# A fused two-layer transformer block on 8 cores: three engines instead of two make the 0/1 spreading matrices, and GpSimd's preparations are reordered

**Trace summary.** The page is one execution under the profiler, slowest core; times in us unless marked ns, Lnnn a source line. Parts: engine busy times, 40 slices in busy tenths (PEclk is TensorE's granted clock), DMA queues, the critical chain, the costliest instruction groups (busy, mean ns, idle before and its releaser), DMA issues.

```text
span 88.5 us, 2067 instructions; the slowest of 8 cores (87.2 to 88.5 us)
## 1 busy us (share of the span) xinstructions
PE 73.5 (83%) x540; PEld 46.7 (53%) x540; DVE 58.4 (66%) x182; ACT 48.1 (54%) x105; POOL 37.0 (42%) x54
## 2 busy tenths in 40 slices
PE   2996666991299859899999699999999699697980
PEld 1342534970256536555545256553679477495770
DVE  3856385798035657999887841562952998985770
ACT  0649557796042627966876666885434444512510
POOL 5954009999970000028999991306000324000000
PEclk9999999999555899999999999999999999999999
DMA  0999980324201890000000000000000000002001
GB/s 5 193 214 268 274 218 7 109 76 118 63 4 11 165 174 10 2 7 6 2 0 2 7 2 0 2 4 7 0 0 0 0 4 0 0 4 62 4 0 59
DMA packets 3451, 4.61 MB, mean 52 GB/s; under 512 B 376, under 2 KB 2712, under 8 KB 3432
## 3 DMA queue, kind: packets, MB, share of 16 engines
q1 hardware_dynamic: 3008, 3.95, 17.7%
q10 hardware_dynamic: 432, 0.53, 2.9%
HBM read 3.40 MB, written 1.05 MB: 50 GB/s over the span
## 4 chain that ended last, share of the span: by engine, by line
PE 62%; ACT 9%; DVE 8%; issue 7%; DMA 5%; POOL 4%; DVEq 1%; ACTq 1%; POOLq 0%
PE pv_bank L1014 10%; PE score_bank L974 9%; PE max_bank L962 8%; DMA spread_base<-spread_in 5%; PE score_bank L898 5%; ACT spread L514 3%; PE turn_max_bank L998 3%; PE max_bank L843 3%; POOL spread L482 2%; ACT k_stack L557 2%; PE max_bank L1119 2%; PE max_bank L1064 2%; POOL parts L492 1%; PE pv_bank L914 1%; ACT parts L524 1%
## 5 line engine op out<-in xcount | busy, mean ns | idle before, releaser
L703 DVE TENSOR_REDUCE neg_max<-max_bank 128x2 f32<-128x512 f32 x32 | 21.5, 687 | 8.7 <-PE max_bank L962 8.6
L585 ACT ACTIVATE probs<-score_bank 128x512 f32<-128x512 f32 x32 | 17.9, 590 | 6.6 <-PE score_bank L974 6.5
L962 PE MATMUL max_bank<-k_stack,q_stack 128*128 128x256 bf16 x64 | 14.7, 288 | 0.1
L974 PE MATMUL score_bank<-q_stack,k_stack 128*128 128x256 bf16 x64 | 13.5, 273 | 0.1
L482 POOL TENSOR_SCALAR spread<-spread_base 128x768 bf16<-128x768 bf16 x4 | 8.8, 2208 | 4.1 <-DVE parts L673 4.1
L1014 PE MATMUL pv_bank<-probs,v_hat 128*32 128x256 f32 x128 | 10.0, 390 | 0.2 <-issue 0.2
L962 PEld LDWEIGHTS max_bank<-k_stack,q_stack 128*128 128x128 bf16 x64 | 6.4, 102 | 5.5 <-issue 3.8
L1022 PE MATMUL max_bank<-blank 128*128 128x512 bf16 x22 | 7.1, 482 | 1.6 <-DVE blank L624 1.6
L974 PEld LDWEIGHTS score_bank<-q_stack,k_stack 128*128 128x128 bf16 x64 | 5.8, 98 | 2.2 <-issue 1.5
L898 PE MATMUL score_bank<-parts,spread 128*128 128x256 bf16 x36 | 6.2, 322 | 0.7 <-ACT k_stack L555 0.7
L424 POOL TENSOR_TENSOR rstd_f<-var_eps_f,half_pow 128x2 f32<-128x2 f32 x2 | 1.4, 712 | 12.0 <-DVE var_eps_f L644 12.0
(11 more groups left out here) (229 smaller groups left out, 152.4 us busy)
## 6 DMA issues: line engine op xcount, KB each, us to landing
w_sb<-w SPq DMA_DIRECT2D x1, 904.0 KB, 5.5
w_sb<-w SPq DMA_DIRECT2D x1, 512.0 KB, 6.9
qk_parts<-parts SPq DMA_DIRECT2D x2, 192.0 KB, 2.9
k_stack<-qk_parts SPq DMA_DIRECT2D x2, 192.0 KB, 4.7
q_stack<-qk_parts SPq DMA_DIRECT2D x2, 192.0 KB, 5.3
w_sb<-w ACTq DMA_DIRECT2D x1, 258.0 KB, 5.9
x_sb<-x SPq DMA_DIRECT2D x2, 128.0 KB, 3.3
xT_sb<-xT SPq DMA_DIRECT2D x1, 256.0 KB, 7.0
```

The costliest lines, as they stand in the source:

```text
L585: nc.scalar.activation(probs[:, e % PROBS_RING, :], score_bank[e % RING][:, :], ACT.Exp, scale=SCALE).then_inc(exp_done, 1)
L703: nc.vector.tensor_reduce(neg_max[:, m // GROUP, :, m % GROUP], max_bank[m % RING][:, :].rearrange("p (t s) -> p t s", t=TT), AX.X, ALU.ma ...
L962: return nc.tensor.matmul(out_cols, q_stack[n][:, j, tile_of(t)], k_stack[n][:, half, j, :], start=True, stop=True)
L974: return nc.tensor.matmul(score_bank[e % RING][:, tile_of(t, S)], k_stack[n][:, half, j, tile_of(t)], q_stack[n][:, j, :], start=True, sto ...
```

**Old kernel.**

| what | us |
|---|---|
| median of 3 runs (lowest to highest) | 90.35 (89.9 to 90.61) |
| the profiled execution's own time | 90.08 |
| its span on the slowest core (all: 87.2 to 88.5) | 88.5 |
| busy: TensorE, VectorE, ScalarE, GpSimd | 73.5, 58.4, 48.1, 37.0 |
| TensorE's transposes of sequence 0's normalised x | 7.37 to 7.75 |
| GpSimd's low parts of sequence 1 | 21.80 to 23.10 |
| SyncE's last read of sequence 1's stack: issue, median to landing | 28.81, 5.3 |
| first product of the steady stretch of maxima and scores | 33.15 |
| TensorE busy between 35.5 and 60 | 23.56 of 24.50 |

**Computes.**

```python
x = L0_attn_x                                  # 16 x 256 x 128, float32
x = x + softmax_attention(layernorm(x))        # 16 heads of 8, biases bq, bk, bv, bp
x = x + ffn0(layernorm(x))                     # x @ weight.T + pooled(x) @ disha
x = x + linear_attention(layernorm(x))         # elu(q)+1, elu(k)+1, biases
x = x + ffn1(layernorm(x))                     # ternary weights, low-rank part, relu squared

def _L0_ffn_ref(x, weight, disha):
    result = jnp.einsum('bsd,od->bso', x, weight)
    r = disha.shape[0]
    pooled = x.reshape(*x.shape[:-1], x.shape[-1] // r, r).sum(axis=-2)
    return result + pooled @ disha
```

**Patch.** ScalarE makes matrices 0 to 2 (two of them ahead of its copy of sequence 0's xnT and one behind it), VectorE 3 to 5, and GpSimd 6 and 7; before, ScalarE made 0 to 3, all ahead of that copy, and GpSimd 4 to 7. GpSimd's weight sums come directly behind its matrices and ahead of sequence 1's low parts; the sums of x and bp are a stage of their own, later. ScalarE's middle parts of sequence 1 come ahead of its eviction of the second k chunk. TensorE waits for the makers of each chunk's matrices.

```diff
--- before.py
+++ after.py
@@ -62,7 +62,9 @@
 CHUNK = 2
 CHUNKS = PAIRS // CHUNK
 SPREAD_COLS = 2 * 3 * P
-SPREADS_BY_ACT = 4
+SPREADS_BY_ACT = range(0, 3)
+SPREADS_BY_DVE = range(3, 6)
+SPREADS_BY_POOL = range(6, 8)
 
 
 W1 = {"q": 0, "k": 128, "v": 256, "bv": 384, "bq": 512, "bk": 513, "bp": 514, "bc": 515}
@@ -85,9 +87,9 @@
 
 
 
-BESIDE = [("high", 1), ("spread_q", 1), ("spread_k", 1), ("middle", 1), ("v", 0), ("spread_q", 2), ("spread_k", 2), ("pooled", 0), ("consts", 0),
-          ("centre", 0), ("stack", 1), ("spread_q", 3), ("spread_k", 3), ("v", 1), ("centre", 1), ("lowrank", 0), ("scales", 0)]
-BESIDE_AT = (0, 0, 1, 2, 3, 4, 5, 5, 5, 6, 9, 8, 9, 11, 10, 12, 18)
+BESIDE = [("high", 1), ("spread_q", 1), ("middle", 1), ("spread_k", 1), ("v", 0), ("spread_q", 2), ("spread_k", 2), ("consts", 0),
+          ("centre", 0), ("stack", 1), ("spread_q", 3), ("spread_k", 3), ("v", 1), ("centre", 1), ("lowrank", 0), ("scales", 0), ("x_bp", 0)]
+BESIDE_AT = (0, 0, 1, 1, 3, 4, 5, 5, 6, 9, 8, 9, 11, 10, 12, 18, 2)
 PREP = [("fc_raw", 0), ("fc_raw", 1), ("proj_turn", 0), ("proj_turn", 1), ("centre_fc", 0), ("centre_fc", 1)]
 PREP_AT = (45.5, 49.0, 51.0, 52.0, 52.0, 53.5)
 TAIL0_AT = (31.5, 32.5, 33.5, 34, 36, 39, 41, 43, 44, 45, 47.5, 50.5, 53.5, 53.5, 55.5, 56.5, 57.5,
@@ -101,8 +103,8 @@
 
     last = N * H
     steps = [(None, None, [(name, n)]) for name, n in
-             [("warm_up", 0), ("stats", 0), ("apply", 0), ("fill", 2), ("turned", 0), ("stats", 1), ("qk", 0), ("apply", 1), ("fill", 2), ("high", 0),
-              ("middle", 0), ("turned", 1), ("spread_q", 0), ("spread_k", 0), ("qk", 1)]]
+             [("warm_up", 0), ("stats", 0), ("apply", 0), ("fill", 2), ("make_spread", 0), ("turned", 0), ("stats", 1), ("make_spread", 1), ("qk", 0), ("apply", 1), ("fill", 2),
+              ("high", 0), ("middle", 0), ("turned", 1), ("spread_q", 0), ("make_spread", 2), ("spread_k", 0), ("qk", 1), ("pooled", 0)]]
     core = last + LAG
     timed = [(BESIDE_AT, BESIDE), (PREP_AT, PREP), (TAIL0_AT, [(name, 0) for name in TAIL[1:]])]
     for s in range(core + len(PV_AFTER) + len(TAIL)):
@@ -261,7 +263,7 @@
         ln_var = {t: sem(f"ln_var_{t}") for t in norms}
         ln_rstd = {t: sem(f"ln_rstd_{t}") for t in norms}
         xn_done, xn_turned, xnT_done = sem("xn_done"), sem("xn_turned"), sem("xnT_done")
-        spread_base_in, spread_by_act, spread_by_pool = sem("spread_base_in"), sem("spread_by_act"), sem("spread_by_pool")
+        spread_base_in, spread_by_act, spread_by_dve, spread_by_pool = sem("spread_base_in"), sem("spread_by_act"), sem("spread_by_dve"), sem("spread_by_pool")
         spread_q_mm, spread_k_mm, q_first, q_spread, k_spread = sem("spread_q_mm"), sem("spread_k_mm"), sem("q_first"), sem("q_spread"), sem("k_spread")
         q_mm, k_mm, v_mm, v_done = sem("q_mm"), sem("k_mm"), sem("v_mm"), sem("v_done")
         part_hi, part_rest, part_mid, part_lo = sem("part_hi"), sem("part_rest"), sem("part_mid"), sem("part_lo")
@@ -424,7 +426,7 @@
                     pool.tensor_tensor(rstd[t][n][:, :], var_eps[t][n][:, :], half_pow[:, :], ALU.pow).then_inc(ln_rstd[t], 1)
                 return stage
 
-            def pooled():
+            def pooled(_):
 
                 pool.wait_ge(w2_in, 16)
                 pool.tensor_tensor(w2c("ffn"), w2c("ffn"), w2c("disha"), ALU.add).then_inc(pooled_done, 1)
@@ -452,7 +454,7 @@
                     pool.wait_ge(tern_signs, 2 * (HC + m))
                     pool.tensor_tensor(tern[:, m, :], tern_pos[:, m, :], tern_neg[:, m, :], ALU.subtract).then_inc(tern_done, 1)
 
-            def x_plus_bp():
+            def x_plus_bp(_):
 
                 for n in per_seq:
                     pool.wait_ge(x_in[n], 16)
@@ -474,32 +476,27 @@
                     pool.wait_ge(xn_done, TT)
                     ones_beside_v(n)
 
-            def make_spread():
-
-                pool.wait_ge(part_lo, 2)
-                pool.wait_ge(spread_base_in, 16)
-                for j in range(SPREADS_BY_ACT, PAIRS):
-                    pool.tensor_scalar(spread[:, j].rearrange("p a b c -> p (a b c)"), spread_base[:, 0:SPREAD_COLS], pair_mask(j), None,
-                                       ALU.mult).then_inc(spread_by_pool, 1)
+            def make_spread(i):
+
+                if i == 2:
+                    pool.wait_ge(part_lo, 2)
+                    pool.wait_ge(spread_base_in, 16)
+                    for j in SPREADS_BY_POOL:
+                        pool.tensor_scalar(spread[:, j].rearrange("p a b c -> p (a b c)"), spread_base[:, 0:SPREAD_COLS], pair_mask(j), None,
+                                           ALU.mult).then_inc(spread_by_pool, 1)
 
             def low_part(n):
 
-                if n == 0:
-                    make_spread()
-                else:
+                if n == 1:
                     for a in range(2):
                         pool.wait_ge(part_mid, 2 * n + a + 1)
                         pool.tensor_tensor(parts[n][:, a, 2, :], rest[n][:, a, :], parts[n][:, a, 1, :], ALU.subtract).then_inc(part_lo, 1)
 
-            def add_weights(_):
-                pooled()
-                x_plus_bp()
-
             def ternary_weights(_):
                 scales()
                 ternary()
 
-            run_plan(stages={"stats": inv_std("a0"), "apply": apply, "middle": low_part, "pooled": add_weights,
+            run_plan(stages={"stats": inv_std("a0"), "apply": apply, "middle": low_part, "make_spread": make_spread, "pooled": pooled, "x_bp": x_plus_bp,
                              "scales": ternary_weights, "x1": inv_std("f0"), "x2turn": x2turn})
 
         @block.scalar
@@ -509,10 +506,14 @@
             act.dma_start(w1_sb[:, :], w1).then_inc(w1_in, 16)
             act.wait_ge(consts_made, 2)
             nc.scalar.activation(table_probe[:, :], minus_one[:, :], ACT.Exp).then_inc(table_in, 1)
-            act.wait_ge(spread_base_in, 16)
-            for j in range(SPREADS_BY_ACT):
-                nc.scalar.activation(spread[:, j].rearrange("p a b c -> p (a b c)"), spread_base[:, 0:SPREAD_COLS], ACT.Copy,
-                                     scale=pair_mask(j)).then_inc(spread_by_act, 1)
+
+            def make_spread(i):
+
+                if i < 2:
+                    act.wait_ge(spread_base_in, 16)
+                    for j in SPREADS_BY_ACT[2:] if i else SPREADS_BY_ACT[0:2]:
+                        nc.scalar.activation(spread[:, j].rearrange("p a b c -> p (a b c)"), spread_base[:, 0:SPREAD_COLS], ACT.Copy,
+                                             scale=pair_mask(j)).then_inc(spread_by_act, 1)
 
             def consts(_):
 
@@ -614,7 +615,7 @@
                 return stage
 
             run_plan(core=core,
-                     stages={"turned": turned, "high": high_part, "middle": middle_part, "spread_q": spread_q, "spread_k": spread_k, "consts": consts, "centre": centre, "lowrank": lowrank, "fc_raw": fc_raw_stage,
+                     stages={"make_spread": make_spread, "turned": turned, "high": high_part, "middle": middle_part, "spread_q": spread_q, "spread_k": spread_k, "consts": consts, "centre": centre, "lowrank": lowrank, "fc_raw": fc_raw_stage,
                              "proj_turn": proj_turn, "centre_fc": centre_fc, "send_max": send_max, "yT": yT_copy, "x2turn": x2turn,
                              "elu": elu, "state": state, "y1turn": y1turn, "relu2_0": relu2(0), "relu2_1": relu2(1)})
 
@@ -657,6 +658,14 @@
                 for t in range(TT):
                     nc.vector.tensor_scalar(xn[n][:, t, :], x_sb[n][:, t, :], mv["a0"][n][:, t, 0:1], rstd["a0"][n][:, t:t + 1],
                                             ALU.subtract, ALU.mult).then_inc(xn_done, 1)
+
+            def make_spread(i):
+
+                if i > 0:
+                    dve.wait_ge(spread_base_in, 16)
+                    for j in SPREADS_BY_DVE[0:1] if i == 1 else SPREADS_BY_DVE[1:]:
+                        nc.vector.tensor_scalar(spread[:, j].rearrange("p a b c -> p (a b c)"), spread_base[:, 0:SPREAD_COLS], pair_mask(j), None,
+                                                ALU.mult).then_inc(spread_by_dve, 1)
 
             def high_part(n):
 
@@ -832,7 +841,8 @@
                                                    x3[n][:, t, :], ALU.mult, ALU.add).then_inc(x4_done, 1)
 
             run_plan(core=core,
-                     stages={"stats": stats_a0, "apply": apply, "high": high_part, "middle": low_part, "spread_q": spread_q, "v": v, "scales": scales,
+                     stages={"stats": stats_a0, "apply": apply, "make_spread": make_spread, "high": high_part, "middle": low_part,
+                             "spread_q": spread_q, "v": v, "scales": scales,
                              "round_max": round_max, "rest_max": rest_max, "yraw": yraw, "yscale": yscale,
                              "x1": x1_stage, "x2": x2_stage, "elu": elu, "state": state, "y1scale": y1scale, "x3": x3_stage,
```

(9 more changed lines are left out.)

**Effect.**

| what | before, us | after, us |
|---|---|---|
| median of 4 runs (lowest to highest) | 90.23 (89.9 to 90.61) | 85.77 (85.42 to 86.14) |
| span of the slowest core (all cores) | 88.5 (87.2 to 88.5) | 84.2 (83.0 to 84.2) |
| mean granted clock, by core | 0.961 to 0.981 | 1.000 on all |
| centring product starts, by core | 23.48 to 23.95 | 19.05 to 19.92 |
| first score product starts, by core | 32.18 to 33.49 | 27.38 to 28.26 |

What follows compares the result with a forecast made beforehand. The opening was taken as bound by one chain through GpSimd, whose matrices delay the weight sum. Terms 3.5 + 1.8 + 1.2 - 0.7 - 0.5 gave about 5.3 us, 5.0 kept: 85.3 us, between 83.9 and 87.3.

Steps and rivals of the forecast that it cites:

- The main term: Opening: GpSimd makes two matrices, not four, before the weight sum; TensorE's wait before the centring product, about 3.5 us, goes.
- The centring product near 20 us: Opening: weight sum near 18 us, low parts near 19, TensorE going straight on to the centring product near 20.
- The clock: After the centring wait: without the idle stretch the clock stays full; 1.5 to 2 us gained, 1.8 in the sum.
- The front: Kernel start: with two matrices ahead instead of four, ScalarE's first xnT copy starts about 1.2 us earlier.
- VectorE's matrices: Opening: three matrices mostly in VectorE's gaps, about 0.8 us each, may push the first maximum; 0.5 us off the sum.
- The middle copy: Opening, ScalarE: sequence 1's middle copy now precedes a k_stack eviction and gives back 0.7 us.
- The loop and the tail: After the opening: both should shift whole, as TensorE is busy 23.6 of 24.5 us there.
- The other side: Opening: VectorE's and GpSimd's matrices slow each other, stall and half clock return, time 91.5 us; slower given 0.02.

**Why the prediction was right: GpSimd's two matrices fewer, with some terms mis-sized.**

The forecast was 85.3 us, 5.0 less than before; measured were 85.77, 4.5 less. From slowest core to slowest core the span fell by 4.3 us: 0.4 up to the first q product, 3.5 from there to the centring product, 1.4 from there to the first score product, less 0.9 in front of sequence 1. The main term was right. The others missed in both directions, and that their errors nearly cancelled in the sum is luck.

**The main cause holds.** I had said that TensorE stood still for 3.5 us because GpSimd made four 0/1 matrices at 2.2 us each ahead of the weight sum of the centring product. With only the makers changed (ScalarE 3, VectorE 3, GpSimd 2) and the order left as it was, the kernel took 86.05 us, 0.9529 of the time before, and the full change beside it took 85.88 us, 0.953. So the new makers are the whole gain, and the new order adds nothing measurable to it. GpSimd's two matrices fewer are the larger part of it: with the new order and four matrices on ScalarE, the kernel took 88.63 us (0.985) when GpSimd made the other four, and 86.64 us (0.960) when VectorE made two of these. With GpSimd's four the weight sum ended at 22.49 us and TensorE still waited 2.03 us. The smaller part, 0.6 to 0.8 us, is ScalarE's earlier copy of xnT, told below. The new order alone gave 1.5%; it does not add to the rest, as both shorten the same wait.

**The centring product near 20 us.** It started at 19.92 on the slowest core, with the weight sum done at 17.51 and the low parts at 19.60. This step was right to a few tenths.

**The clock: its link to the wait holds, its size was taken from an extreme core.** I took 1.5 to 2 us for the clock, from one core that ran at half clock (1.2 GHz of 2.4) for 5.6 us. Before, two cores had 0.50 and 0.51 of full clock from 23.7 to 29.3 us and the other six 0.70 to 0.73. After, all have 1.00. When the kernel before was given 32 idle products in its wait, the wait stayed and the clock stayed full to 30 us: 88.78 us, 0.986 (0.9815 to 0.9905), or 1.3 us by that ratio. That is what the clock is worth by itself in that kernel. The first score product came 2.9 us sooner on core 0 there, but sequence 1 then had to wait for its stack reads. The Trainium skill, in TensorE: Matmul & The Clock Gate, section "What's actually happening", says that the throttled state is the default and that activity releases it; the run with idle products agrees, as the clock stayed at 1.00 where it had been 0.50.

In the changed kernel, from the centring product to the first score product core 5 takes 8.34 us. Before, core 0 took 9.72 (1.4 more), and the six cores at 0.70 to 0.73 took 8.50 to 8.72 (0.2 to 0.4 more). So 0.2 to 1.4 us were left of the term, as 1.12 us of the gain go into a new wait: TensorE needs the bfloat16 identity, which ScalarE makes behind k_stack evictions. I had allowed about 1 us for such things.

**The front: mis-sized.** I had said that the first xnT copy waits for ScalarE's four matrices and would start 1.2 us sooner with two. It started 0.41 us sooner, at 8.62. What the sum left out is that the transposes it reads stand behind TensorE's 18 warm-up products, and when these end differs by core. They start 0.43 us apart at first and 0.21 us apart later, half and full pace; the pace changed at 5.40 us on core 0 before and at 7.07 on core 5 after, while the profile gives the granted clock as 1.00 there all along. The transposes started anywhere from 7.03 to 8.26 us before and from 7.03 to 8.14 after. In the changed kernel the core with the latest transposes is also the one that ends last, and on it the copy had little to gain. With four matrices put ahead of the copy again, VectorE and GpSimd making two each of the other four, the kernel took 86.64 us against 85.88: the term is worth 0.6 us by the ratios and 0.8 by the medians, not 1.2, and that run holds a dip of the clock on two cores as well.

**VectorE's matrices: cheaper.** I had priced them at 0.8 us each from a float32 row. They took 0.42 us, against ScalarE's 0.93 and GpSimd's 2.20 for a matrix of the same size. The first maximum's reduction started at 14.46, 0.38 us sooner than before, so they delayed nothing. The Trainium skill, in VectorE: DVE Perf Modes, section "The perf-mode tier table (the rule you actually need)", puts tensor_scalar on bfloat16 in SBUF at four results a cycle and on float32 at two; the 0.42 us fit that direction, and the float32 row was the wrong one to scale from.

**The middle copy: about 0.2 lost, not 0.7.** I had priced at 0.7 us that ScalarE copies sequence 1's middle parts ahead of a k_stack eviction. The fifth maximum product started at 17.95, against 18.11 before, while the chain ahead of it was 0.38 sooner.

**The loop and the tail do not shift quite whole.** The first score product came 5.23 us sooner from slowest core to slowest core, the end 4.3. The difference is the 0.89 us that TensorE stands idle before sequence 1's first product at 30.93 us, with the last stack read landing at 30.64. I had kept 0.3 us for this and needed about 0.9. The profile names VectorE's maxima there, but the one needed was done at 29.43, and on three of the eight cores it names the read.

**The other side.** The feared slowing of VectorE and GpSimd by each other did not come: GpSimd's matrices took 2204 ns in the median, 2208 before.

**What to carry to other kernels.**

When an engine makes constants that others wait for, price the same instruction on every engine first: here GpSimd, which made half of them, was five times slower per matrix than VectorE. Moving two matrices to VectorE was worth 2.5%, where the reordering behind them gave 1.5% alone and nothing on top of the new makers. Price a removed wait on the slowest core, and look for what else stands behind the freed instruction (a warm-up, a constant made late, a read that lands just in time), since each took part of what the sum promised. Before bulk reads are moved ahead of a small send on one DMA queue, check who waits for the small one.

**What the runs showed of the hardware that was not expected.**

- A DMA of 4 KB issued at 24.89 us behind four reads of 192 KB on SyncE's queue released its waiter only at 30.29 us, 0.3 us after the last of the reads had landed (29.97). Sent ahead of them, at 23.00 in the changed kernel, it held nothing up. With the reads put ahead the kernel took 0.9904 of the time before, against 0.953. The Trainium skill, in DMA: Bandwidth & Descriptors, section "Queues, rings and completion order", says that each of the DMA engines takes the descriptors of a ring in order; the run agrees.
- The half clock does not follow every thin stretch. In the run with only the makers changed, core 5 had 1.28 busy us from 26 to 28 and a granted clock of 0.52 from 28 to 30; core 5 of the changed kernel had 2.29 busy us from 26 to 29, idled 0.89 us at 30, and kept 1.00. The other seven cores of the makers' run kept 1.00 as well, with the same program. In the kernel before with idle products, cores 0, 4 and 7 had 0.98, 0.93 and 0.90 busy us from 28 to 30 and then a clock of 0.59 to 0.68; cores 2 and 5, with 0.98 and 0.94, kept 1.00. What decides between them stays open.
